# Graph convolution with slice attention: destination tiles in ascending instead of descending order

## The edit

The tiles are taken in ascending order: every `NT - 1 - i` becomes `i`, the gathers take the chunks from 0 up, and the tables that say which chunk belongs to which tile are computed for that order. The quarters of a tile's messages are all made right behind the sum of the next tile (`DONE_BY[i] = 4 * i`), where before there were three behind each of the first twelve tiles and up to six behind the later ones.

```diff
-DONE_BY = [min(3 * i, 4 * i) if i <= 12 else min(4 * i, 36 + (i - 12) * 6) for i in range(NT)]
-assert DONE_BY[NT - 1] == 4 * (NT - 1)
+DONE_BY = [4 * i for i in range(NT)]
...
-        prv_t, lo_i, hi_i = (cut(ringi, EC) for _ in range(3))
+        nxt_t, lo_i, hi_i = (cut(ringi, EC) for _ in range(3))
...
-            nc.gpsimd.iota(chunk_no, [[-P, EC]], base=ET - 1, channel_multiplier=-1, allow_small_or_imprecise_dtypes=True)
+            nc.gpsimd.iota(chunk_no, [[P, EC]], base=0, channel_multiplier=1, allow_small_or_imprecise_dtypes=True)
...
-                    at = ET - 1 - c
                     nc.gpsimd.indirect_dma_start(
                         ring[:, c % RING, :], None, (msg1, msg2)[layer],
-                        bass.IndirectOffsetOnAxis(ap=idx[:, at:at + 1].bitcast(u32), axis=0)).then_inc(slot_full[c % RING], 16)
+                        bass.IndirectOffsetOnAxis(ap=idx[:, c:c + 1].bitcast(u32), axis=0)).then_inc(slot_full[c % RING], 16)
...
-                j = NT - 1 - q
+                j = q
                 rows = TAIL if j == NT - 1 else P
                 act.dma_start(xin[0:rows, q % 2, :], x[j * P:j * P + rows, :]).then_inc(x2_full[q % 2], 16)
...
-                j, c = NT - 1 - n // CH, n % CH
+                j, c = n // CH, n % CH
                 act.wait_ge(lo_ready, NT * CH + n + 2)
...
-                j = NT - 1 - i
+                j = i
                 act.wait_ge(swT_done, i + 1)
...
             def hidden(i):
-                rows = base[:, NT - 1 - i, :]
+                rows = base[:, i, :]
                 dve.wait_ge(agg_done, i + 1)
...
             def second(i):
-                rows = base[:, NT - 1 - i, :]
+                rows = base[:, i, :]
                 dve.wait_ge(agg_done, NT + i + 1)
...
-                if i == 0:
+                if i:
+                    dve.wait_ge(swT_done, i)
+                if i == NT - 1:
                     c.done(nc.vector.tensor_scalar(out=hsum[:, :], in0=hsum[:, :], scalar1=mask[:, :], scalar2=None, op0=ALU.mult))
-                else:
-                    dve.wait_ge(swT_done, i)
```

More of the change, by code:

```diff
@@ L26 @@
 STEPS = SHARE * NT
-PAD_CHUNKS = EC * P - ET
 ROW = 3 * D
@@ L246, in load_edges @@
                     sp.dma_start(t[r0:r0 + 1, EC - 1, 0:E - whole], arr[whole:E].rearrange("(t e) -> t e", t=1)).then_inc(loaded, 16)
-                lasts = arrays[0][P - 1:E:P].rearrange("(t e) -> t e", e=1)
+                firsts = arrays[0][P:E:P].rearrange("(t e) -> t e", e=1)
                 for c in range(EC):
-                    lo, hi = (1, P) if c == 0 else (0, min(P, ET - c * P))
-                    first = c * P + lo - 1
-                    sp.dma_start(prv_t[lo:hi, c:c + 1], lasts[first:first + hi - lo, :]).then_inc(loaded, 16)
+                    m = min(P, ET - 1 - c * P)
+                    sp.dma_start(nxt_t[0:m, c:c + 1], firsts[c * P:c * P + m, :]).then_inc(loaded, 16)
             sp.wait_ge(pads_set, 1)
@@ L336, in _ @@
             nc.gpsimd.memset(rel_t, 0)
-            nc.gpsimd.memset(prv_t, NO_NODE).then_inc(pads_set, 1)
+            nc.gpsimd.memset(nxt_t, NO_NODE).then_inc(pads_set, 1)
             nc.gpsimd.memset(ones[:, :], 1.0)
@@ L542, in step_starts @@
             def step_starts(ch, ready):
[L544 to L549, removed]
+                ch.done(nc.vector.tensor_scalar(out=lo_i, in0=dst_t[:, :, 0], scalar1=7, scalar2=None, op0=ALU.logical_shift_right))
+                nc.vector.memset(lo_i[0:1, 0:1], 0)
+                ch.done(nc.vector.tensor_scalar(out=hi_i, in0=nxt_t, scalar1=7, scalar2=None, op0=ALU.logical_shift_right))
+                ch.done(nc.vector.tensor_tensor(out=start_lo, in0=lo_i, in1=chunk_no, op=ALU.add))
+                ch.done(nc.vector.scalar_tensor_tensor(out=start_hi, in0=hi_i, scalar=1.0, in1=chunk_no, op0=ALU.add, op1=ALU.add))
                 for c in range(EC):
@@ L559, in step_tables @@
                 dve.wait_ge(steps_mm, 1)
-                ch.done(nc.vector.scalar_tensor_tensor(out=nt_of, in0=step_no, scalar=float(1 + PAD_CHUNKS), in1=bank["agg0"][:, 0:STEPS],
+                ch.done(nc.vector.scalar_tensor_tensor(out=nt_of, in0=step_no, scalar=1.0, in1=bank["agg0"][:, 0:STEPS],
                                                        op0=ALU.add, op1=ALU.subtract))
-                ch.done(nc.vector.scalar_tensor_tensor(out=seg[:, :], in0=nt_of, scalar=float(P), in1=bank["t0"][:, 0:STEPS],
+                ch.done(nc.vector.scalar_tensor_tensor(out=seg[:, :], in0=nt_of, scalar=-float(P), in1=bank["t0"][:, 0:STEPS],
                                                        op0=ALU.mult, op1=ALU.add))
-                ch.done(nc.vector.tensor_scalar(out=seg[:, :], in0=seg[:, :], scalar1=-float(P * (NT - 1)), scalar2=None, op0=ALU.add))
                 ch.done(nc.vector.tensor_copy(idx[:, :], bank["agg1"][:, 0:EC * P]))
@@ L656, in _ @@
             ch.done(nc.vector.tensor_tensor(out=drops[:, :, 0:P - 1], in0=key_i[:, :, 0:P - 1], in1=key_i[:, :, 1:P], op=ALU.is_gt))
-            ch.done(nc.vector.tensor_tensor(out=drops[:, :, P - 1], in0=hi_i, in1=key_i[:, :, 0], op=ALU.is_gt))
+            ch.done(nc.vector.tensor_tensor(out=drops[:, :, P - 1], in0=key_i[:, :, P - 1], in1=hi_i, op=ALU.is_gt))
             ch.done(nc.vector.tensor_reduce(out=drop_n, in_=drops.rearrange("p c e -> p (c e)"), axis=AX.X, op=ALU.add))
@@ L721, in messages @@
                 if c == 0:
-                    rows = base[:, NT - 1 - q, :]
+                    rows = base[:, q, :]
                     dve.wait_ge(self_mm, NT + q + 1)
@@ L945, in message @@
                     pe.wait_ge(h_ready, q + 1)
-                    transpose_rows(NT + q, base[:, NT - 1 - q, :])
+                    transpose_rows(NT + q, base[:, q, :])
                 products(NT + q, 0, (c,))
```

## What the kernel has to compute

```python
# x (2500, 256); 40000 edges, dst sorted ascending; 8 relations
dst = (2500 * uniform(40000) ** 2).astype(int32)      # dense at low node numbers
def _rgcn_layer(x, W, self_w, b, src, dst, edge_type, num_nodes):
    xW = jnp.einsum('ni,rio->rno', x, W)              # (8, 2500, 256)
    msg = xW[edge_type, src]
    agg = jax.ops.segment_sum(msg, dst, num_segments=num_nodes)
    return agg + x @ self_w + b
h = relu(_rgcn_layer(layernorm(x), W1, self_w1, b1, ...))
x = x + _rgcn_layer(h, W2, self_w2, b2, ...)
# then, on layernorm(x), 8 heads of 64 channels and 64 slices:
slice_weights = softmax((x_mid @ W_slice + b_slice) / temp)
slice_token = einsum('bhnc,bhng->bhgc', fx_mid, slice_weights) / (sum of the weights + 1e-5)
out_slice = attention over the 64 slice tokens of each head
x = x + (out_slice spread back by slice_weights) @ W_out + b_out
```

## The kernel as it stood

| what | us |
|---|---|
| median of 3 runs | 1249.27 (1244.63 to 1256.16) |
| the profiled execution, its time | 1253.99 |
| its span | 1252.2 |
| PE busy | 985.7 |
| POOL busy | 712.4 |
| gathers (L360), 626 times, POOL busy | 596.0 |
| idle of POOL just before them | 350.3 |
| aggregation matmuls (L966), PE busy | 454.8 |
| idle of PE just before them | 192.5 |

### Its profile

The page is one execution under the profiler, slowest core; times in us unless marked ns, Lnnn a source line. Parts: engine busy times, 40 slices in busy tenths (PEclk is TensorE's granted clock), DMA queues, the critical chain, the costliest instruction groups (busy, mean ns, idle before and its releaser), DMA issues.

```text
span 1252.2 us, 16261 instructions
## 1 busy us (share of the span) xinstructions
PE 985.7 (79%) x3482; PEld 481.6 (38%) x3482; DVE 442.0 (35%) x811; ACT 297.1 (24%) x532; POOL 712.4 (57%) x730
## 2 busy tenths in 40 slices
PE   4899995778778788887887785787877877877678
PEld 3444442343333333333432332443443433323357
DVE  4888884132222223222320041443333321100324
ACT  0555553121111112211220030332222211100122
POOL 1566665774554554455467706777777777777000
PEclk9999998687887778777875585887787766655769
DMA  5445556675565556556565535555555555555102
GB/s 134 164 188 193 192 187 229 188 226 174 168 194 162 180 179 193 180 177 189 181 207 159 157 117 156 154 154 157 155 148 147 154 152 152 156 158 156 34 9 73
DMA packets 81120, 201.46 MB, mean 161 GB/s; under 512 B 16104, under 2 KB 30044, under 8 KB 81084
## 3 DMA queue, kind: packets, MB, share of 16 engines
q0 software_dynamic: 40064, 123.12, 34.9%
q1 hardware_dynamic: 22948, 40.84, 9.1%
q10 hardware_dynamic: 18072, 37.11, 8.1%
HBM read 135.53 MB, written 65.47 MB: 161 GB/s over the span
## 4 chain that ended last, share of the span: by engine, by line
PE 44%; issue 18%; DMA 17%; POOL 16%; ACT 2%; DVE 1%; POOLq 0%; SPq 0%; ACTq 0%; DVEq 0%; PEldq 0%
PE agg L966 19%; DMA ring<-msg,idx 17%; PE c L871 12%; POOL ring L360 9%; POOL area L368 7%; PE t L934 3%; PE c L1059 3%; PE self L866 2%; PE c L927 2%; PE tr L918 1%; ACT area L428 1%; ACT area L424 1%; PE c L938 1%; DMA msg<-area 0%; ACT xT L414 0%
## 5 line engine op out<-in xcount | busy, mean ns | idle before, releaser
L360 POOL DMA_INDIRECT ring<-msg,idx x626 | 596.0, 952 | 350.3 <-PE agg L966 176.9
L966 PE MATMUL agg<-ring,onehot 128*128 x1992 | 454.8, 358 | 192.5 <-issue 115.8
L966 PEld LDWEIGHTS agg<-ring,onehot 128*128 x1992 | 201.6, 101 | 446.2 <-issue 410.7
L871 PE MATMUL c<-area,xT 128*128 128x512 f32 x640 | 313.7, 632 | 12.6 <-DVE area L606 12.6
L871 PEld LDWEIGHTS c<-area,xT 128*128 128x128 f32 x640 | 125.5, 206 | 157.5 <-issue 105.6
L368 POOL TENSOR_TENSOR area<-area 128x512 bf16<-128x512 f32 x80 | 112.1, 1401 | 92.7 <-ACT area L428 92.7
L424 ACT CAST area<-c 128x512 bf16<-128x512 f32 x160 | 93.0, 581 | 275.7 <-PE c L871 274.8
L606 DVE TENSOR_TENSOR area<-c,area 128x512 f32<-128x512 f32 x160 | 110.0, 688 | 118.3 <-ACT area L424 117.2
L428 ACT CAST area<-area 128x512 bf16<-128x512 f32 x160 | 99.1, 620 | 71.5 <-DVE area L606 69.9
L714 DVE TENSOR_TENSOR xn<-agg,base 128x256 f32<-128x256 f32 x20 | 8.5, 425 | 290.0 <-PE agg L966 290.0
L746 DVE TENSOR_TENSOR base<-agg,base 128x256 f32<-128x256 f32 x20 | 8.5, 425 | 219.5 <-PE agg L966 219.5
(11 more groups left out here) (155 smaller groups left out, 462.2 us busy)
## 6 DMA issues: line engine op xcount, KB each, us to landing
msg<-area SPq DMA_DIRECT2D x80, 384.0 KB, 2.3
msg<-area ACTq DMA_DIRECT2D x80, 384.0 KB, 2.6
ring<-msg,idx POOLq DMA_INDIRECT x626, 3.1
xin<-in_x SPq DMA_DIRECT2D x19, 128.0 KB, 2.3
xin<-in_x ACTq DMA_DIRECT2D x19, 128.0 KB, 2.9
out<-onehot SPq DMA_DIRECT2D x19, 128.0 KB, 1.7
area<-in_L_gnn_W ACTq DMA_DIRECT2D x2, 1024.0 KB, 10.3
area<-in_L_gnn_W SPq DMA_DIRECT2D x2, 1024.0 KB, 7.7
```

The lines of the kernel that those rows point to most:

```text
L360: nc.gpsimd.indirect_dma_start(ring[:, c % RING, :], None, (msg1, msg2)[layer], bass.IndirectOffsetOnAxis(ap=idx[:, at:at + 1].bitcast(u32 ...
L871: last = mm(chunk[c % 2][:, :], xT[:, par, k, :], wrel[:, k, c * CW:(c + 1) * CW], start=(k == 0), stop=(k == K2 - 1))
L966: last = mm(aggs[i % 2], onehot[:, bass.ds(c + i, 1), :].rearrange("p a n -> p (a n)"), ring[:, bass.ds(c % RING, 1), part * D:(part + 1) ...
```

## A guess before measuring

The prediction took the gather's 1.25 us pace to bound dense tiles and TensorE sparse ones, with the 20-chunk lead spent elsewhere. 25 + 9 + 18 = 52, rounded down: 1249 + 49 = 1298 us, 1272 to 1318 in 8 of 10 cases.

## Timing with the edit

The changed kernel took 1298.24 us (1296.06 to 1298.63) against 1250.4 us for the kernel before (four executions each). That is 48 us slower, as forecast. The profiled spans are 1296.7 and 1252.2 us, 44.5 apart.

The account below looks back on a forecast made before the run.

Parts of the forecast that it names:

- The lead of the ring is lost: Both gather-and-add passes: sparse tiles no longer fill the 20-chunk ring for the dense tile, which starts empty at the gather's pace.
- The dense tile of layer 1 loses 25 us: First pass, tile 0: 71 chunks go from 64 us (0.90 per chunk) to 89 us at 1.25 per chunk, +25 us.
- Tile 1, right behind it, loses 9 us: First pass, second tile: 29 chunks without messages ahead each lose 0.32 us against a 0.93 us pace, +9 us.
- Layer 2 loses 18 us, because nobody hides TensorE's backlog at the end of the pass: Second pass: TensorE's backlog over 13 sparse tiles is about 24 us; the ring formerly hid all but some 6; +18 us.
- The schedule of the quarters costs nothing: First pass: 80 message quarters stay in TensorE's order, four per tile, eight still following the last tile; 0 us.
- Even bursts as the way to a faster kernel: Message stretch, counter-case: even four-quarter bursts and fresher tiles gain 0.5 us on each of 80 quarters; 1240 us; faster by over 1%: 0.05.

## Afterwards

### Why the total was right, and two of its terms were not

The kernel became 48 us slower, 1298.24 us against a forecast of 1298. The main cause is the order: with ascending tiles and the old schedule of message quarters the kernel took 1282.29 us, 32 us over the kernel before. A second cause, 16 us, is the even schedule of the quarters, which the prediction had put at nothing. The sum came out to the microsecond by luck: the term for the dense tile was 6 us too large, 7 us of saving were left out, and with the two small terms at the ends (-3.3 and -5.0 us in the profiles) these made up for the schedule.

**The lead of the ring is lost (right, and the main cause).** GpSimd issues a gather every 1.25 us. Where TensorE has messages or slice weights between few chunks, GpSimd gets up to 20 gathers ahead, as many as the ring holds: when TensorE reached the dense tile of layer 1 in the kernel before, 261 were issued and 241 chunks added. In the old order that tile came last and used them up. In the new order it starts with none: TensorE waited 37.1 us for landings in it, where it had waited 2.9. At the far end, with the ring full, the last gather of layer 2 was issued 28.1 us before the last sum and not 5.7. That it is the lead, and not a slower TensorE, was shown by holding GpSimd to 10 gathers ahead: the old order then took 1271.03 us, 20 more, and the new one 1298.65, unchanged. The distance between the orders shrank from 48 to 28 us.

**The dense tile of layer 1 loses 25 us (too large).** The prediction took 0.90 us per chunk, 71 chunks in the window 664 to 728 us, as if the tile began there. That window's own row counts 186 matmuls, which are 62 chunks: 1.03 us each. The tile began at 655.0 us, where the zeroing matmul of its bank stands in the timeline, and ended at 728.9: 73.9 us. After, it took 93.0 us, from the first gather on, where 89 were forecast. The term is +19.

**Tile 1, right behind it, loses 9 us (right).** It went from 28.9 us (after its burst of quarters) to 37.6. Yet with the old schedule the whole pass of layer 1 got only 20.1 us longer, not 19 + 9 = 28. A term was left out: the tile at the head of the pass pays for its start, in either order. The sparse tile with 5 chunk steps took 11.5 us at the head, from the first gather to its sum, and 4.4 us at the end of the pass, where its chunks lie ready. That gives back 7 of the 8 us, as the dense tile's own start is in its 93.0.

**Layer 2 loses 18 us, because nobody hides TensorE's backlog at the end of the pass (right).** The pass got 20.5 us longer. The forecast was a backlog of 24 us where 6 had been; the last sum came 28.1 us behind the last gather where it had been 5.7. Halving the lead in the old order cost 12.7 us in this pass.

**The schedule of the quarters costs nothing (wrong).** The prediction's reason, that the 80 quarters stay in TensorE's order, counted work alone. With the even schedule put alone into the kernel before, it took 1262.02 us, 11 more; on top of the new order it costs 16. It matters on which quarter a burst ends. With the same order, bursts of four and the same work, shifted so that they end on the second quarter of a tile, the changed kernel took 1258.67 us; shifted to end on the third, 1299.01 us; unshifted, ending on the fourth, 1298.24 us. The 40 us are 39 us of aggregation (busy and idle) behind the bursts: behind a burst that ends on the second quarter, four or five chunks pass in 1.5 to 1.8 us, while behind the others a chunk starts every 1.05 us. The half clock at the start of a burst is not it: both shifts cut the self product from 673 to 420 ns, and only one of them was faster.

The sequencer's own records show how the quick chunks come about. Its first instruction behind a burst is recorded 4.3 us before TensorE reaches the tile where the burst ended on the second quarter, 2.6 us where it ended on the first, and 1.8 us where it ended on the third or the fourth. The last two are the bursts in which a quarter waits for its PSUM bank: over the pass behind tile 1 there were 36 such waits in the changed kernel, 19 with the shift to the third quarter, 2 with the shift to the second. The sequencer takes 1.05 us for a turn of the loop, and so it has four turns done in one case and one in the other. This fits the Trainium skill, Perfetto Trace Analysis, section Tensor Engine Instruction (MATMUL, LD_WEIGHTS): once an instruction is pushed into the wait queue, the sequencer goes on to decode the next one. The trace agrees as far as nothing waits: the sequencer had loaded the next tile's end at 607.50 us, when the self product and two quarters, 4.3 us of matmuls, had only begun. But it also shows that a weight load waiting for a semaphore holds the sequencer's load back: in the changed kernel it is recorded at 649.73 us, the moment at which the last quarter's wait for its bank was over, with 1.8 us of matmuls left.

The 2.5 us between the two leads, times the 17 bursts that were shifted, make an estimate of 43 us, against the 40 measured. The old schedule of three and six quarters ends on the second quarter behind 6 of the tiles and on the first behind 3, and the even one never does: by the same estimate 18 us, where 11 and 16 were measured.

**Even bursts as the way to a faster kernel did not come.** The prediction had named a gain of 0.5 us on each quarter as the strongest case against itself. In the form of the change they cost time. Whether the bursts that end on the second quarter would make the old order faster was not run.

### What to carry to other kernels

Where a prefetch ring lies between a producer with a fixed pace and a consumer with uneven work, put the stretches in which the consumer is slow first: the lead that they build is spent on the dense ones, and at the end nothing is left in the ring. That order was worth 32 us here. The time between the last issue of the producer and the last use tells which way a kernel lies (5.7 us against 28.1 here). Before a burst of work is resized in an engine's order, look at what its last instructions wait for: the turns of a loop behind it can be hidden under instructions that wait for nothing. And take the price of a stretch from where it really begins, or from the count in its row, and not from a round window.

### What the runs showed of the hardware

- A turn of TensorE's loop over chunks (register compare, wait for a landing, three matmuls with addresses from a register) takes 1.05 us at either clock in most tiles: 0.53 us busy and 0.52 idle at the full clock (1.00 granted), 0.82 and 0.23 at the half clock (0.50 granted). In a few tiles it took about 1.16 us; why is open. The Trainium skill, Advanced Engine Details and Errata, section Control Flow Timing, puts a compare-and-branch at about 108 ns. The records of this loop's compare-and-branch last 0.20 to 0.21 us (median 0.211), about twice that.
- The first four or five turns behind a self product and two quarters that wait for no bank started 0.33 us apart, as the sequencer had walked them before.
- A control instruction of TensorE's sequencer was recorded within 0.1 us of the start of the last weight load ahead of it that had to wait for a semaphore (649.73 and 649.73 us, 607.50 and 607.43 us), with up to 4.3 us of matmuls still ahead of it.
- An indirect gather of one chunk (128 rows of 1536 bytes) kept GpSimd busy for 0.945 us and could be repeated every 1.25 us. It landed 3.0 to 3.1 us after its issue. These are medians, alike in all eight profiles.
